# A decoder layer on Trainium2: no warming matmuls, chunk 4 staged ahead of the first group's product, wider logarithms, earlier steps of the second half, two output queues

### What is the reference?

```python
q, k, v = heads(n @ Wq.T), heads(n @ Wk.T), heads(n @ Wv.T)      # n = layernorm(x), 16 heads of 16
diff = max(|q|^2 + |k|^2 - 2 q.k, 0)
c = 1 + 2 * diff / max((1 - |q|^2) * (1 - |k|^2), 1e-6)
x = x + (softmax(-arccosh(c)) @ v) @ Wo.T                        # where c <= 1 the distance is 0
x = x + softmax((n @ Wq + bq) . (ctx @ Wk + bk) / 4) @ (ctx @ Wv + bv) @ Wo + bo
h = int8_rows(layernorm(x)) @ ternary(w1).T                      # 256 -> 1024
h = silu(depthwise_conv(h, 3 taps) + conv_b)
x = x + int8_rows(h) @ ternary(w2).T                             # 1024 -> 256
```

### What was edited?

The warming matmuls at the start (16 in all) and the memset that feeds them go; those before the FFN and before its second product stay. VectorE copies chunk 4 before the product of group 0, not behind it. One of four passes that sum the magnitudes of the FFN weights goes from ScalarE to VectorE. Logarithms, and all exponentials but the last two, take two groups in one instruction. In the second half of the queries VectorE's normalising of the attention's output, its transposed copy and what follows them are listed earlier, the clipping of the weights later, and TensorE's transposes of the first half's probabilities later. GpSimd makes the convolution's taps earlier. The transposes of the cross attention's output are listed ahead of the matmuls that put the residual into PSUM. ScalarE centres the second half for the FFN, with the sign turned, and the scale of that half is -127 in turn. The second output half is sent from ScalarE's queue.

```diff
@@ -156,7 +156,6 @@
         TAP = S[:, NG:NG + 2, :].rearrange("p m c -> p (m c)")[:, 0:TAPS * 2 * len(CONV_PAIRS) * P].rearrange("p (k c f) -> p k c f", k=TAPS, f=P)
         OUT = Z
 
-        WARM = U[:, GROUPS - 1, 0:P // 2].bitcast(BF16)
 
         pA = ps("pA", [P, 4, 512])
         pB_banks = ps("pB", [P, 4, 512])
@@ -174,7 +173,7 @@
         wqk_in = [sem(f"wqk{k}_in") for k in range(DK)]
         wst_in = [sem(f"w{i + 1}_in") for i in range(2)]
 
-        c_set, e_set, id_made, warm_set = sem("c_set"), sem("e_set"), sem("id_made"), sem("warm_set")
+        c_set, e_set, id_made = sem("c_set"), sem("e_set"), sem("id_made")
         w_abs, w_tot, w_mean, w_rec, w_ready = (
             sem(s) for s in ("w_abs", "w_tot", "w_mean", "w_rec", "w_ready"))
         w_scaled, w_cut = ([sem(f"{s}{i + 1}") for i in range(2)] for s in ("w_scaled", "w_cut"))
@@ -686,6 +685,12 @@
             v.wait_ge(n["moments"], tt + 1)
             v.tensor_scalar(n["dst"][:, tt, :], n["src"](tt), n["mv"][:, tt, 0:1], None, ALU.subtract).then_inc(n["xn"], 1)
 
+        def act_centre(a, tt):
+
+            n = norms["F"]
+            a.wait_ge(n["moments"], tt + 1)
+            a.activation(n["dst"][:, tt, :], n["src"](tt), ACT.Identity, scale=-1.0, bias=n["mv"][:, tt, 0:1]).then_inc(n["xn"], 1)
+
         def dve_absmax(v, tt):
             v.wait_ge(norms["F"]["xn"], tt + 1)
             v.tensor_reduce(am[:, 0, tt:tt + 1], FXN[:, tt, :], AX.X, ALU.max, apply_absolute_value=True).then_inc(am_made, 1)
@@ -717,7 +722,7 @@
         def dve_quant_scale(v, tt):
 
             v.wait_ge(f_step[tt], 2)
-            v.tensor_scalar(sc[:, tt:tt + 1], rc[:, 0, tt:tt + 1], norms["F"]["rs"][:, tt:tt + 1], 127.0, ALU.mult, ALU.mult).then_inc(f_step[tt], 1)
+            v.tensor_scalar(sc[:, tt:tt + 1], rc[:, 0, tt:tt + 1], norms["F"]["rs"][:, tt:tt + 1], (127.0, -127.0)[tt], ALU.mult, ALU.mult).then_inc(f_step[tt], 1)
 
         def dve_quant(v, tt):
             v.wait_ge(f_step[tt], 3)
@@ -783,11 +788,15 @@
                                    in1=X2[:, tt, :], op0=ALU.mult, op1=ALU.add).then_inc(o_made, 1)
 
 
-        def act_wsum(a, i):
+        def act_wsum(a, i, n):
 
             a.wait_ge(wst_in[i], 16)
-            for n in range(2):
-                a.activation(S[:, NG + 2 * i + n, :], Wst[:, i, n * FH:(n + 1) * FH], ACT.Abs, accum_out=wsum[:, n, i:i + 1]).then_inc(w_abs, 1)
+            a.activation(S[:, NG + 2 * i + n, :], Wst[:, i, n * FH:(n + 1) * FH], ACT.Abs, accum_out=wsum[:, n, i:i + 1]).then_inc(w_abs, 1)
+
+        def dve_wsum(v, i, n):
+
+            v.wait_ge(wst_in[i], 16)
+            v.tensor_reduce(wsum[:, n, i:i + 1], Wst[:, i, n * FH:(n + 1) * FH], AX.X, ALU.add, apply_absolute_value=True).then_inc(w_abs, 1)
 
         def dve_wmean(v):
             v.wait_ge(w_tot, 1)
@@ -854,28 +863,18 @@
                 a.activation(S[:, m, :], U[:, m, :], ACT.Sqrt)
                 a.activation(R1[:, m, :], U[:, m, :], ACT.Sqrt, bias=1.0).then_inc(s_made, 1)
 
-        def act_ln(a, m):
+        def act_ln(a, m, n):
 
             if m in POOL_SUMS:
-                a.wait_ge(sum_made, POOL_SUMS.index(m) + 1)
+                a.wait_ge(sum_made, POOL_SUMS.index(m + n - 1) + 1)
             else:
-                a.wait_ge(last_sum_made, DVE_SUMS.index(m) + 1)
-            if m in ONE_ROOT:
-                a.activation(S[:, m, :], U[:, m, :], ACT.Ln, bias=1.0, scale=2.0).then_inc(ln_made, 1)
-            else:
-                a.activation(S[:, m, :], U[:, m, :], ACT.Ln).then_inc(ln_made, 1)
-
-        def act_weights(a, m):
-            a.wait_ge(ln_made, m + 1)
-            a.activation(U[:, m, :], S[:, m, :], ACT.Exp, scale=-1.0 if m in ONE_ROOT else -2.0).then_inc(w_made, 1)
-
-        def act_weighing(a, first):
-
-            act_ln(a, first)
-            for m in range(first + 1, first + NG):
-                act_ln(a, m)
-                act_weights(a, m - 1)
-            act_weights(a, first + NG - 1)
+                a.wait_ge(last_sum_made, DVE_SUMS.index(m + n - 1) + 1)
+            bias, scale = (1.0, 2.0) if m in ONE_ROOT else (0.0, 1.0)
+            a.activation(S[:, m:m + n, :], U[:, m:m + n, :], ACT.Ln, bias=bias, scale=scale).then_inc(ln_made, n)
+
+        def act_weights(a, m, n):
+            a.wait_ge(ln_made, m + n)
+            a.activation(U[:, m:m + n, :], S[:, m:m + n, :], ACT.Exp, scale=-1.0 if m in ONE_ROOT else -2.0).then_inc(w_made, n)
 
         def act_px(a, tt, b):
             a.wait_ge(sx_read, NG * tt + b + 1)
@@ -967,6 +966,10 @@
             n = 2 * len(CONV_PAIRS)
             for k in range(TAPS):
                 g.tensor_tensor(TAP[:, k], ident[:, :].unsqueeze(1).broadcast_to([P, n, P]), CW[:, 0:n, k].unsqueeze(2).broadcast_to([P, n, P]), ALU.mult).then_inc(taps_made, 1)
+
+        def out_half(e, tt):
+            e.wait_ge(o_made, tt + 1)
+            e.dma_start(out_v[:, tt, :], OUT[:, tt, :]).then_inc(out_done, 16)
 
         block = stack.enter_context(nc.Block())
         DVE_SUMS = [m for m in range(GROUPS) if m not in POOL_SUMS]
@@ -993,9 +996,7 @@
                              (XWo[:, :, :], xwo.rearrange("(k p) o -> p k o", p=P)),
                              (bo[:, :], xbo.partition_broadcast(P)), (CW[:, :, :], cw), (CB[:, :], cb)):
                 sp.dma_start(dst, src).then_inc(late_in, 16)
-            for tt in halves:
-                sp.wait_ge(o_made, tt + 1)
-                sp.dma_start(out_v[:, tt, :], OUT[:, tt, :]).then_inc(out_done, 16)
+            out_half(sp, 0)
             sp.wait_ge(out_done, 16 * TT)
 
         @block.gpsimd
@@ -1022,11 +1023,11 @@
             g.wait_ge(last_sum_made, len(DVE_SUMS))
             for i in range(2):
                 pool_wround(g, i)
+            pool_taps(g)
             pool_rstd(g, "E", (1,))
             g.wait_ge(w_cut[1], 2)
             for i in range(2):
                 pool_wput(g, i)
-            pool_taps(g)
             for tt in halves:
                 pool_rstd(g, "F", (tt,))
 
@@ -1045,21 +1046,28 @@
                 act_qk(a, tt)
             act_v(a)
             act_eT(a, 0)
-            act_wsum(a, 0)
+            for n in range(2):
+                act_wsum(a, 0, n)
             act_distances(a, 0)
             act_eT(a, 3)
             act_eT(a, 5)
-            act_wsum(a, 1)
+            act_wsum(a, 1, 0)
             act_distances(a, 1)
             for m in range(NG):
                 act_root(a, m)
             a.preload_act_table_set("natural_log_exp_and_others")
-            act_weighing(a, 0)
+            for m in (0, 2):
+                act_ln(a, m, 2)
+                act_weights(a, m, 2)
             a.preload_act_table(ACT.Sqrt)
             for m in range(NG, 2 * NG):
                 act_root(a, m)
             a.preload_act_table_set("natural_log_exp_and_others")
-            act_weighing(a, NG)
+            act_ln(a, NG, 2)
+            act_weights(a, NG, 2)
+            act_ln(a, NG + 2, 2)
+            for m in (NG + 2, NG + 3):
+                act_weights(a, m, 1)
             act_ot(a, 1)
             for bs in ((0, 1), (2, 3)):
                 for b in bs:
@@ -1074,8 +1082,9 @@
             act_xo(a, 1)
             act_zxT(a)
             a.preload_act_table(ACT.Silu)
-            for tt in halves:
-                act_x2(a, tt)
+            act_x2(a, 0)
+            act_centre(a, 1)
+            act_x2(a, 1)
             for tt in halves:
                 act_xqT(a, tt)
             act_row(a, sr_full, pB[1], srow, sr_read)
@@ -1085,10 +1094,10 @@
                 act_silu(a, i)
             act_row(a, zr2_full, pB[2], zrow, zr_read)
             act_zq(a)
+            out_half(a, 1)
 
         @block.vector
         def _(v):
-            v.memset(WARM, 1.0).then_inc(warm_set, 1)
             v.wait_ge(x_in, 16)
             for tt in halves:
                 dve_centre_x(v, tt)
@@ -1098,8 +1107,9 @@
             dve_norms(v)
             dve_eT(v, 1)
             dve_eT(v, 2)
+            dve_eT(v, 4)
             dve_u(v, 0)
-            dve_eT(v, 4)
+            dve_wsum(v, 1, 1)
             for m in range(1, GROUPS - 1):
                 if m not in ACT_RELU:
                     dve_recip(v, m)
@@ -1126,25 +1136,25 @@
             dve_qx(v, 0)
             dve_max(v, 0, 0)
             dve_max(v, 0, 1)
+            dve_z(v, 1)
             dve_less_max(v, 0, 0)
+            dve_zT(v, 1)
+            dve_less_max(v, 0, 1)
             dve_max(v, 0, 2)
-            dve_less_max(v, 0, 1)
-            dve_z(v, 1)
-            dve_max(v, 0, 3)
             dve_less_max(v, 0, 2)
-            dve_less_max(v, 0, 3)
-            dve_zT(v, 1)
-            dve_wcut(v, 0, 0)
-            dve_wcut(v, 0, 1)
             v.wait_ge(y_full, TT)
             dve_moments(v, "E", (1,))
             dve_x1b(v, 1)
+            dve_max(v, 0, 3)
             dve_normalise(v, "E", 1)
+            dve_less_max(v, 0, 3)
+            dve_exT(v, 1)
+            for n in range(2):
```

(24 more changed lines are left out.)

### What does the profiler show before the change?

How to read it: one execution, slowest core, us unless ns; L and a number is a source line. 1 busy time by engine, 2 the same in 40 slices (tenths; PEclk the granted TensorE clock), 3 DMA queues, 4 the chain that set the end, 5 groups by cost and what they waited for, 6 DMA issues and landing times.

```text
span 110.6 us, 1895 instructions; the slowest of 8 cores (101.3 to 110.6 us)
## 1 busy us (share of the span) xinstructions
PE 89.6 (81%) x756; PEld 65.9 (60%) x756; DVE 71.9 (65%) x154; ACT 64.0 (58%) x93; POOL 27.6 (25%) x31
## 2 busy tenths in 40 slices
PE   6889969488884699987695798769959899997960
PEld 2244659477773688755383576568746278883540
DVE  0421934349999999958658957592445939947751
ACT  4023978989899999999913722364243145721240
POOL 7060000007996000000960012992002100000310
PEclk9999888755555555558888758866885788888887
DMA  1979998910000000000000000000000000000002
GB/s 30 202 187 326 360 230 241 153 24 0 6 0 0 3 6 3 0 0 0 0 6 0 0 0 0 6 0 0 0 0 0 0 0 0 0 6 0 0 0 95
DMA packets 4752, 5.21 MB, mean 47 GB/s; under 512 B 1083, under 2 KB 3976, under 8 KB 4744
## 3 DMA queue, kind: packets, MB, share of 16 engines
q1 hardware_dynamic: 4744, 5.09, 18.0%
HBM read 4.83 MB, written 0.26 MB: 46 GB/s over the span
## 4 chain that ended last, share of the span: by engine, by line
PE 35%; issue 26%; DVE 16%; POOL 13%; ACT 4%; DMA 3%; DVEq 1%; POOLq 0%
POOL U L961 8%; PE pB L522 6%; POOL Wst L802 4%; PE pA L437 3%; DMA X<-in_x 3%; PE pB L273 3%; PE pA L474 3%; PE pB L451 2%; PE pA L532 2%; PE pA L507 2%; DVE S L768 2%; PE pB L342 2%; PE pB L313 2%; PE pB L546 1%; PE pB L255 1%
## 5 line engine op out<-in xcount | busy, mean ns | idle before, releaser
L961 POOL TENSOR_TENSOR U<-S,R 128x1024 f32<-128x1024 f32 x4 | 9.3, 2356 | 17.3 <-ACT R L855 17.3
L437 PE MATMUL pA<-ident,R 128*77 128x128 f32 x32 | 6.9, 392 | 2.6 <-ACT R L883 2.6
L342 PE MATMUL pA<-QKT 20*128 20x128 f32 x80 | 5.7, 423 | 4.1 <-DVE U L599 3.2
L870 ACT ACTIVATE U<-S 128x1024 f32<-128x1024 f32 x8 | 8.1, 1041 | 0.0
L437 PEld LDWEIGHTS pA<-ident,R 128*77 128x77 f32 x32 | 6.0, 224 | 3.5 <-ACT R L883 3.2
L342 PEld LDWEIGHTS pA<-QKT 20*128 20x128 f32 x80 | 4.5, 299 | 5.2 <-DVE U L599 4.1
L244 POOL TENSOR_TENSOR Ers<-Eve,minus_half 128x1 f32<-128x1 f32 x2 | 1.1, 549 | 26.1 <-DVE Eve L234 26.1
L262 PE MATMUL pA<-U 128*128 128x512 bf16 x16 | 5.8, 521 | 1.0 <-DVE U L1091 1.0
L522 PE MATMUL pB<-U,S 128*128 128x256 f32 x24 | 6.7, 437 | 0.0
L362 PE MATMUL pB<-U,V 128*32 128x128 f32 x128 | 6.5, 363 | 0.0
L891 ACT ACTIVATE PXT<-pA 77x512 f32<-77x512 f32 x6 | 3.6, 593 | 4.1 <-PE pA L437 4.0
(11 more groups left out here) (177 smaller groups left out, 226.0 us busy)
## 6 DMA issues: line engine op xcount, KB each, us to landing
Wst<-in_w SPq DMA_DIRECT2D x2, 1024.0 KB, 11.4
Wqk<-in_wqk SPq DMA_DIRECT2D x2, 256.0 KB, 5.4
XWkv<-in_xwkv SPq DMA_DIRECT2D x1, 512.0 KB
X<-in_x SPq DMA_DIRECT2D x1, 256.0 KB, 3.6
Wv<-in_wv SPq DMA_DIRECT2D x1, 256.0 KB, 7.0
Wo<-in_wo SPq DMA_DIRECT2D x1, 256.0 KB, 7.2
XWq<-in_xwq SPq DMA_DIRECT2D x1, 256.0 KB, 7.9
XWo<-in_xwo SPq DMA_DIRECT2D x1, 256.0 KB, 8.3
```

What stands on the lines that cost most here:

```text
L342: last = pe.matmul(banks[:, i, o:o + P], left[rows, kt * P:(kt + 1) * P], QKT[rows, c, 1, qh * P:(qh + 1) * P], start=True, stop=True)
L437: last = pe.transpose(pA[0:NS, b, j * P:(j + 1) * P], PX[:, tt, G * b + j, :], ident[:, :])
L870: a.activation(U[:, m, :], S[:, m, :], ACT.Exp, scale=-1.0 if m in ONE_ROOT else -2.0).then_inc(w_made, 1)
L961: e.tensor_tensor(U[:, m, :], a[:, m, :], b[:, m, :], ALU.add).then_inc(made, 1)
```

### How fast was the old version?

| what | value |
|---|---|
| time, median of 3 runs | 112.28 us (112.26 to 112.31) |
| the profiled execution's own time | 112.36 us |
| its span, first to last instruction of the slowest core (core 4) | 110.6 us |
| spans of all cores | 101.3 to 105.6 us (cores 0 to 3), 109.2 to 110.6 us (cores 4 to 7) |
| granted TensorE clock, mean | 0.852 to 0.899 (cores 0 to 3), 0.725 to 0.754 (cores 4 to 7) |
| busy: TensorE, VectorE, ScalarE, GpSimd | 89.6, 71.9, 64.0, 27.6 us |
| ScalarE busy from 23 to 35 us, from 35 to 50 us | 11.58 of 12.00, 14.94 of 15.00 us |
| a ScalarE pass over 128x1024 (L870, mean of 8) | 1041 ns |

### What happened to the run time?

Change in run time: -4.0%.

The kernel after takes 107.72 us (median of 4 runs, 107.52 to 108.21), the kernel before 112.27 us: a ratio of 0.960, with a 95% interval of 0.955 to 0.965. That is 4.6 us less, nearly three times the 1.7 us that were forecast.

The account below looks back on a forecast made before the run. It took the entry into the groups, paced by ScalarE and VectorE from about 22 to 50 us, to decide their end; +1.5 - 1.4 - 0.3 - 0.9 - 0.5 - 0.1 = -1.7 us gave 110.6 us, range 108.9 to 112.6 us.

Parts of the forecast that it names:

- The way to a slower kernel that it named: Without warming, TensorE at half speed through q, k, the transposes and first group: costs 3.6 us, 112.7 us; slower 0.16.
- Start: q and k products at the kernel's start: unwarmed, the first half of eight records at half speed, +1.5 us.
- Entry: Into the groups: earlier chunk copy and one ScalarE pass of 1.04 us less start distances at about 21.3 us, -1.4 us.
- Wider passes: In the groups: some 0.1 us saved a pair, part eaten by the second half's wait for the last sum, -0.3 us.
- Second half of the queries: Normalising at 60.35 us can start about 1 us earlier; transposes put behind it give some back, -0.9 us.
- Residual behind the output's transposes: The residual's 1.34 us leaves the way of the output's transposes and fills a TensorE gap, -0.5 us.
- centring on ScalarE: Centring moved to ScalarE gives 0.1 us.
- Second queue: Second output queue gives about nothing, because the halves are finished one after the other.

### Why was the prediction wrong?

**What it got right.** The direction, and that the start would lose time: on the slowest cores the q and k products took 5.26 us in place of 3.60, their first records at half speed (0.86 us apart, the last ones 0.43). But of the 4.6 us gained about half came from the very change that it counted as a loss. The way to a slower kernel that it named, half speed on through the transposes that feed group 1 (the second of the eight groups in which the first attention is worked), did come about: on the slowest core they ran at a granted clock of 0.50, and group 1's distances came 3.3 us later. The kernel was faster all the same, for the cause that follows.

**The main cause, which it did not have.** It took the 16 warming matmuls at the start for a help whose loss costs 1.5 us. In truth they cost 2.2 to 2.5 us. With the first ten in, TensorE runs the q, k and v products at full speed from their start; at about 11 to 14 us two to eight of the cores fall from a granted clock of 1.00 to 0.81 and stay at or below that. In the profile of before, core 4 fell and core 0 did not; core 4 then brought its output sums at 107.46 us and core 0 at 99.68 us: 7.8 us for the same work, and the metric is the slowest core. The two runs that move only the warming show it. Taken out of the kernel before, it brought 112.28 to 110.13 us; put back into the kernel after, it brought 107.72 to 110.26 us. In 46 executions of kernels with the first ten matmuls the lowest mean clock of a core was 0.716 to 0.753; in 17 without them 0.837 to 0.883. There is no overlap. With zeros in place of ones in the warming's operand the time was 110.43 us, so it isn't that operand's data; with only the three warming matmuls behind v it was 106.13 us, so it isn't every warming either. With the first ten alone it was 112.15 us, that of the kernel before on the same chip (111.83 us), so the ten are enough. By what they bring the clock down is not shown. That the q, k and v products behind them at full speed trip it is a reading that fits; but without the ten, too, the last of the q and k products and all of v's run at full speed (v's take 1.89 us in both kernels), and no core fell to 0.81. The ten without real products behind them were not run.

**The step that failed.** The sum was worked out on core 4, the slowest, as if its clock were given: the warming had one term, the +1.5 us that its loss would cost the start, and the clock behind the start had none. The runs put -2.2 to -2.5 us in the place of that +1.5. The spans by core (101.3 to 105.6 us on four cores, 109.2 to 110.6 us on the others, clocks of 0.852 to 0.899 against 0.725 to 0.754) stood in the profile of the kernel before and entered no term. The gap of 7.8 us at the output sums, between cores with the same instructions, was larger than every term of the sum.

**The terms of the sum, one by one.** The slowest core is core 4 before and core 7 after; core 0 of each, which never had 0.81, is set beside it.

- Start, forecast +1.5 us, for q and k at half speed at first: core 0 came to its first squares, the step behind them, 2.5 us later, and the slowest core 1.5 us later; with the half clock at the transposes behind them GpSimd's first addition of roots came 3.3 to 3.5 us later. That is over twice the forecast, because the loss did not end with q and k: between 14 and 22 us core 7's granted clock was 0.69.
- Entry, forecast -1.4 us, for chunk 4 copied earlier and one pass less on ScalarE: where the clock stayed full up to and through the transposes that feed group 1, the stretch from first squares to first addition of roots fell from 14.52 us (before, core 0) to 14.03 us (after, core 4, 10.61 to 24.64 us): 0.5 us. Where all sixteen of these transposes ran at half clock (3.67 us) it is nothing: 17.44 us in the kernel before with only the warming taken out (core 1) and 17.45 us in the kernel after (core 7, the slowest). The pass taken off ScalarE had no price of its own, as ScalarE had waited 0.45 us for TensorE behind it in the kernel before, ahead of the distances at 22.70 us.
- Wider passes, logarithms and exponentials over two groups at once, forecast -0.3 us: nothing. From the first addition to the statistics of the first half's next layernorm it is 24.61 us before and after on core 0. The passes of 2048 columns start at 36.38, 38.39, 40.20 and 42.19 us (core 7): 1.81 us apart where the next one reads other data, but 2.0 us where an exponential waits for the logarithm just ahead of it, 1.9 us in the mean. Two of 1024, listed so that each exponential had another group's logarithm ahead of it, had taken 0.95 us each, 1.9 us together: what the width saves, the wait takes.
- Second half of the queries, whose normalising and what follows are listed earlier, forecast -0.9 us: from the first to the second half's statistics 1.9 us less on core 0, of which 1.1 us went back ahead of the cross queries, where TensorE now transposes probabilities first. Net 0.8 us on core 0 and 0.5 us on core 2 (15.79 to 15.31 us from the first half's statistics to the cross queries), so this nearly held. With the old lists alone put back this stretch was 0.6 us longer on five cores and 1.3 us on three.
- Residual behind the output's transposes, forecast -0.5 us, and centring on ScalarE, -0.1 us: from the last copies of the cross attention's output to its first reciprocal it is 1.41 us before (73.54 to 74.95, core 0) and 1.36 after on both cores, 0.05 us; from the second half's statistics to the rounded copy 3.10 us before (79.77 to 82.87, core 0) and 2.91 after, 0.2 us. On the slowest core of before the first of the two had been 1.78 us: the 1.34 us of residual matmuls that the forecast counted had been read there, where the granted clock was 0.71 from 70 to 80 us.
- Second queue, forecast nothing: from the start of the output sums to the end of the span it is 3.1 us before (107.46 to 110.6, core 4) and after (102.83 to 105.9, core 7).

The whole reordering is worth 2.0 us with the warming and 2.4 us without it; the forecast had 3.2 us. With the warming cut down to its first ten it is worth nothing (112.15 us beside 111.83), and why is open. How it divides was not settled by whole times: with the old lists of the second half alone put back the kernel took 108.61 us beside 111.83 us for before, which puts those lists between a third and two thirds of it. By the stretches above the entry gives 0 to 0.5 us, the second half 0.5 to 1.3, the residual and the centring 0.2 together, which is 2.0 us at most.

Four pieces from the chain of waits of the kernel after, core 7 (start, length, what):

```profile
19.34 3.62 PE pB L312 x16
...
36.38 1.92 ACT S L873
...
45.42 3.90 ACT S L860 x4
...
89.16 3.89 PE pB L521 x18
```

The first is the price of the change itself, the sixteen transposes that feed group 1 at half clock. The second and third are ScalarE's passes, on the chain at their old length. The last is the convolution at a granted clock of 1.00; in the chain of before, core 4, at 0.81, the same 18 records took 4.73 us. That is what the low clock cost in one stage.

### What carries over to other kernels?

Where cores with the same instructions end apart, price that first: set one quick and one slow core side by side, stretch by stretch, with the granted clock beside each, before summing durations from the slowest. A warming that speeds up one core's start can slow the kernel, as here: judge it by the slowest core in several executions, and try the parts of it one by one, as the three matmuls in the gap behind v (106.13 us) and the ten at the start (112.15 us), each put alone into the kernel after (107.72 us), did opposite things. A pass made twice as wide saves nothing where the one behind it must now wait for its end.

### What was not expected of the hardware?

- The 0.81 comes in pairs of neighbouring cores (0 and 1, 2 and 3, 4 and 5, 6 and 7). In all 46 executions with the first ten matmuls, each core below a mean clock of 0.78 had its neighbour below it too: one pair in 3 executions, two in 17, three in 20, all four in 6. The Trainium skill, "TensorE: Matmul & The Clock Gate", Part 1, speaks of a whole die; here one pair alone fell (cores 6 and 7 at 0.743, with all others at 0.882 or above, in one execution with all the warming put back), so the measurement decides.
- A core that fell has not come back by the end of its span, some 90 us later: from 80 to 100 us the granted clock is 0.81 or below on all 22 fallen cores of the four profiles with the first ten matmuls, and 1.00 on the other ten.
- Two cores of the same kernel and execution differ in when they fall to the half clock: in the kernel after, core 7 was at 0.50 from about 17 us on, core 4 at 1.00 until about 26 us, and the latter ended at 100.8 us, the former at 105.9 us.
